# A chunked state-space stage: the output part one unit later, the next step's channels in pairs over the step, the skip term as matmuls

## The chip, the cores and the metric

The program runs on one core of a Trainium2 chip. A core has five engines with instruction streams of their own: TensorE (PE, matmuls; its weight loads are counted apart as PEld), VectorE (DVE), ScalarE (ACT), GpSimd (POOL) and SyncE (SP). They meet through semaphores only. Matmul results land in PSUM banks, from which ACT and DVE read; POOL works from SBUF here. The metric is the device time of the whole program in microseconds, as the median of several runs; the program before takes 3381.83 us (3381.06 to 3383.38 in 3 runs).

## The reference

The program is a small network on x of 2 sequences with 2048 tokens and 256 features. Six stages follow each other: a mixture of experts, attention in a recurrent form, the same mixture of experts again, a second mixture of experts, the state-space stage, and the second mixture once more. Only the state-space stage is touched. Cut to what matters it is:

```python
zxbcdt = layernorm(x) @ W_in.T                     # 512 z, 512 x, 128 B, 128 C, 8 dt
xBC = silu(sum(xp[:, k:k+l, :] * conv_w[:, k] for k in range(4)) + conv_b)   # causal, by channel
xd  = x4 * softplus(dt + dt_bias)                  # 8 heads of 64
cs  = cumsum(-softplus(dt + dt_bias) * exp(A_log)) # in a chunk
L   = where(lower triangle, exp(cs_l - cs_s), 0)
Y_diag = einsum(C, B, L, xd)                       # within the chunk
state  = exp(cs_last) * state + einsum(B, exp(cs_last - cs), xd)
Y_off  = exp(cs) * (C @ state before the chunk)
y   = Y_diag + Y_off + D * x4                      # D * x4 is the skip term
t   = y * silu(z)
x   = x + (t * rsqrt(mean(t * t) + eps) * norm_w) @ W_out.T
```

The state of a sequence passes from chunk to chunk; the two sequences are independent.

## The kernel before, in words

x stays in SBUF as 32 tiles of 128 tokens. The state-space stage, `ssd`, works in chunks of 128 tokens, and one chunk of one sequence is called a unit here. It takes 16 steps j, and a step has two units, b = 0 and 1, one chunk of each sequence. The first and the last step are written out (`peeled`), the 14 between are a loop on every engine with one step in its body. Each engine's order is the order in which its `body` is written; there is no scheduler.

A step works on the chunk j, and at the same time makes the channels of chunk j+1. On TensorE the order is: csT (transposing the cumulative sums, L1580); `chunk_in` of unit 0 (transposes of the convolved x, and the product of B with C); `before` (C times the old state, L1530); `decays` (differences of the cumulative sums for 8 heads in two halves q, L1516 to L1522, two PSUM banks); the same for unit 1; `transpose_x(j+1)`; `within` of unit 0 (score times xd, 16 matmuls, L1540) and `chunk_state` (L1547); `before` of unit 1; all six channel blocks of both units together, `channels(j+1)`, 36 matmuls of 256 columns (L1488); `within` and `chunk_state` of unit 1. Then, for each unit: `transpose_out` (u to uT, L1555), `gates(j+1)` (z for the next chunk, 6 matmuls of 512 columns, L1496), `project_out` (12 matmuls of 256 columns with W_out, L1564). Products in f32 are split into a high and a low part and take three matmuls; the low part is the difference of the PSUM result and its rounded high part.

ACT copies PSUM to SBUF (x_tok L1296, gb L1301, the channels L1259), takes the exponentials of the decays (L1306), the silus of the convolved channels (L1270) and of z (L1276), the squares of u (L1319) and the high part of uT (L1323). Exponentials and silus need different function tables, so each step has two table loads. DVE multiplies xd (L1416), the scores (L1422, decay times gb), Y_off (L1452), the convolution of five of the six blocks (first tap L1377, three more L1381), y plus the within part (L1394), u = y times z (L1400), the state's sum (L1404), the low part uT_lo (L1438), and at last x plus the scaled projection (L1445). POOL makes dx = D * x_tok (L1185), xdd (L1190), y + dx (L1194), the decay of the state (L1196), the convolution of the sixth block (L1165 to L1171) and the inverse root (L1209).

All matmul banks are named `s_ssd_bank` in the rows. A wait such as `at_least(pe, done, n)` holds the engine until a semaphore has the count n.

## Time and profile before

| What | Value |
|---|---|
| Median of 3 runs | 3381.83 us |
| The profiled execution: its own time, its span | 3390.25 us, 3388.1 us |
| Busy in the span: PE, PEld, DVE, ACT, POOL | 77%, 63%, 63%, 35%, 37% |
| State-space stage, 2461.76 to 3119.04 | 657.28 us |
| of that the entry, until csT of the first step | 19.66 us |
| PE busy in the stage | 529.97 us |
| Mean granted clock of PE in the stage | 0.79 |
| What stands before the stage and behind it | 2461.76 us and 269.06 us |

The stage's beginning is the end of the exponentials of its preparation (L1243), its end the last addition to x (L1445). Busy time is the time in which an engine executes; the granted clock is the share of full speed that the throttle gave to TensorE. In the attention stage, of which two rows are shown, a loop pass holds two of 16 periods, and 1024 of the 8192 matmuls of L2404.

### The profile page before, as it was taken

The page shows a single profiled execution, that of the slowest core. Times are in us where ns is not written, and L with a number is a line of the kernel's source. Part 1 is how long each engine was busy: PE and PEld are TensorE (multiplying, and loading weights), DVE is VectorE, ACT ScalarE, POOL GpSimd, SP SyncE. Part 2 cuts the span into 40 slices and gives each one's busy share as a digit, 9 for nine tenths or more (in the row PEclk, how much of TensorE's full clock was granted, in tenths as well). Part 3 has the DMA queues.
Part 4 walks back from the last instruction along what each step waited for, and adds up shares of the span by engine and source line. Part 5 has one row for each costly group of instructions (what it writes and reads, how often), then busy time and mean ns, then how long its engine had stood idle before and what let it go on. Part 6 is the DMA issues. An engine that isn't in the chain of part 4 may idle for free. (4 is left out here: it accounts for less than half of the span.)

```text
span 3388.1 us, 97407 instructions
## 1 busy us (share of the span) xinstructions
PE 2602.2 (77%) x36608; PEld 2144.6 (63%) x36608; DVE 2137.4 (63%) x5216; ACT 1200.8 (35%) x3093; POOL 1240.1 (37%) x1359
## 2 busy tenths in 40 slices
PE   6689973677777777777689971699678887777899
PEld 6677763566666666667677751577556666565676
DVE  4676653866676776635676654686556666665776
ACT  4275542333333333314375541111233333333210
POOL 2124535544444353303124446530244444443000
PEclk9899996888898888877899995799677777777899
DMA  4114441000000000003124442210000000000000
GB/s 148 40 57 141 141 129 39 22 27 17 23 23 23 23 23 17 4 4 100 38 63 141 140 147 73 72 38 1 27 1 0 0 0 0 0 0 26 7 20 26
DMA packets 120864, 154.00 MB, mean 45 GB/s; under 512 B 20362, under 2 KB 102682, under 8 KB 120450
## 3 DMA queue, kind: packets, MB, share of 16 engines
q0 software_dynamic: 26016, 71.08, 7.4%
q1 hardware_dynamic: 94434, 77.07, 7.1%
q8 instruction: 300, 4.92, 0.6%
q14 instruction: 114, 0.93, 0.1%
HBM read 98.01 MB, written 50.07 MB: 44 GB/s over the span
## 5 line engine op out<-in xcount | busy, mean ns | idle before, releaser
L570 POOL DMA_INDIRECT s_ffn_xg<-xn_rows,s_ffn_row_index x286 | 270.7, 946 | 461.1 <-PE s_ffn_xT_ps L761 249.7
L2223 DVE STREAM_TRANSPOSE s_attn_S<-s_attn_o 128x128 f32<-128x128 f32 x256 | 79.0, 309 | 263.0 <-PE s_attn_o L2404 254.9
L2404 PE MATMUL s_attn_o<-s_attn_MQ,s_attn_S 32*32 32x40 f32 x8192 | 153.3, 211 | 98.6 <-issue 62.7
L409 PE MATMUL s_ffn_y_ps<-s_ffn_w_hi,s_ffn_xT_hi 128*128 128x512 f32 x512 | 217.8, 425 | 1.5 <-DVE s_ffn_odd L941 1.5
L195 PE MATMUL s_ffn_xT_ps<-ident,s_ffn_en_xn 128*128 128x128 f32 x256 | 60.3, 324 | 188.7 <-DVE s_ffn_en_xn L164 186.4
L409 PE MATMUL s_ffn_y_ps<-s_ffn_w_lo,s_ffn_xT_hi 128*128 128x512 f32 x512 | 205.2, 401 | 0.0
L409 PE MATMUL s_ffn_y_ps<-s_ffn_w_hi,s_ffn_xT_lo 128*128 128x512 f32 x512 | 204.9, 400 | 0.0
L687 DVE TENSOR_TENSOR s_ffn_exT_lo<-s_ffn_xT_ps,s_ffn_exT_hi 128x256 fp32r<-128x256 f32 x286 | 121.4, 424 | 122.3 <-ACT s_ffn_exT_hi L607 121.4
L2404 PEld LDWEIGHTS s_attn_o<-s_attn_MQ,s_attn_S 32*32 32x32 f32 x8192 | 127.9, 117 | 108.9 <-issue 107.4
L936 DVE SCALAR_TENSOR_TENSOR x<-s_ffn_y_ps,s_ffn_combine,x 128x256 f32<-128x256 f32 x256 | 123.3, 482 | 112.2 <-PE s_ffn_y_ps L409 65.7
L409 PE MATMUL s_ffn_gu_ps<-s_ffn_gu_hi,s_ffn_exT_hi 128*128 x572 | 186.4, 326 | 0.4 <-issue 0.3
L213 ACT COPY s_ffn_en_xT<-s_ffn_xT_ps 128x256 f32<-128x256 f32 x128 | 47.8, 374 | 351.4 <-PE s_ffn_xT_ps L195 351.1
L409 PE MATMUL s_ffn_gu_ps<-s_ffn_gu_lo,s_ffn_exT_hi 128*128 x572 | 162.3, 284 | 0.0
L409 PE MATMUL s_ffn_gu_ps<-s_ffn_gu_hi,s_ffn_exT_lo 128*128 x572 | 162.1, 283 | 0.0
L195 PEld LDWEIGHTS s_ffn_xT_ps<-ident,s_ffn_en_xn 128*128 128x128 f32 x256 | 34.5, 160 | 201.2 <-DVE s_ffn_en_xn L164 101.7
L1883 POOL DMA_INDIRECT s_attn_late_rows<-ys_rows,s_attn_late_index x128 | 126.3, 987 | 49.6 <-issue 36.6
L91 POOL DMA_INDIRECT s_ffn_late_rows<-ys_rows,slot_index x128 | 128.6, 1004 | 38.4 <-issue 37.9
L607 ACT CAST s_ffn_exT_hi<-s_ffn_xT_ps 128x256 fp32r<-128x256 f32 x286 | 107.5, 376 | 87.3 <-PE s_ffn_xT_ps L761 87.0
L1381 DVE SCALAR_TENSOR_TENSOR s_ssd_conv<-s_ssd_xbc,s_ssd_conv_w,s_ssd_conv 128x256 f32<-128x256 f32 x240 | 127.8, 532 | 8.6
L2389 PE MATMUL s_attn_o<-s_attn_Gm,s_attn_v_rows 32*32 32x80 f32 x4096 | 117.0, 253 | 19.6 <-issue 11.4
L409 PEld LDWEIGHTS s_ffn_y_ps<-s_ffn_w_hi,s_ffn_xT_hi 128*128 128x128 f32 x512 | 97.8, 191 | 44.8 <-issue 22.5
L1564 PE MATMUL s_ssd_bank<-s_ssd_wo_hi,s_ssd_uT_hi 128*128 128x256 f32 x128 | 48.3, 378 | 93.5 <-DVE s_ssd_uT_lo L1438 93.5
(392 smaller groups left out, 8556.6 us busy)
## 6 DMA issues: line engine op xcount, KB each, us to landing
ys_rows<-s_ffn_ys SPq DMA_DIRECT2D x286, 128.0 KB, 1.7
xn_rows<-s_ffn_en_xn SPq DMA_DIRECT2D x64, 128.0 KB, 1.7
s_ffn_xg<-xn_rows,s_ffn_row_index POOLq DMA_INDIRECT x286, 2.8
x<-in_L_attn_x_dram SPq DMA_DIRECT2D x4, 1024.0 KB, 9.8
s_ffn_staged<-n_L_ffn_expert_gate_dram SPq DMA_DIRECT2D x16, 256.0 KB, 3.9
s_ffn_staged<-in_L_ffn_expert_up_dram SPq DMA_DIRECT2D x16, 256.0 KB, 4.4
s_ffn_staged<-n_L_ffn_expert_down_dram SPq DMA_DIRECT2D x8, 512.0 KB, 6.3
s_ffn_staged<-in_L_ffn_expert_w_dram SPq DMA_DIRECT2D x16, 256.0 KB, 4.8
```

Source lines behind the costliest of these rows:

```text
L91: self.nc.gpsimd.indirect_dma_start(self.rows[:, t % self.ring, r, :], None, self.pending.rows, bass.IndirectOffsetOnAxis(ap=self.pending. ...
L195: mm = nc.tensor.transpose(self.xT_ps[t % 2][:, k * P:(k + 1) * P], self.xn[:, t % self.RX, k * P:(k + 1) * P], g.ident[:])
L409: mm = nc.tensor.matmul(out, l, r, start=(start and n == 0), stop=(stop and n == 2))
L570: nc.gpsimd.indirect_dma_start(xg[:, i % XG, :], None, xn_rows, bass.IndirectOffsetOnAxis(ap=row_index[:, i:i + 1], axis=0)).then_inc(xg_l ...
L607: nc.scalar.copy(exT_hi[:, j % 2, :], xT_ps[j % 2][:, 0:D]).then_inc(e_xhi, 1)
L687: nc.vector.tensor_tensor(exT_lo[:, j % 2, :], xT_ps[j % 2][:, 0:D], exT_hi[:, j % 2, :].bitcast(F32), ALU.subtract).then_inc(e_xlo, 1)
L936: nc.vector.scalar_tensor_tensor(x[:, t, :], y, c, x[:, t, :], ALU.mult, ALU.add).then_inc(even_done, 1)
L1381: op = nc.vector.scalar_tensor_tensor(conv[:, c], src, w, conv[:, c], ALU.mult, ALU.add)
L1883: nc.gpsimd.indirect_dma_start(late_rows[:, r % 2, b, :], None, pending.rows, bass.IndirectOffsetOnAxis(ap=late_index[:, b, r:r + 1], axis ...
L2223: nc.vector.transpose(S[:], src[:, :, half * STEP + HT:(half + 1) * STEP]).then_inc(S_done, 1)
L2389: mm = nc.tensor.matmul(o_ps[u % 2][h, bg * 2 * STEP:(bg + 1) * 2 * STEP], v_rows[h, par, bg * UT + u, :], Gm[h, u // 2 % 2, u % 2 * BG + ...
L2404: mm = nc.tensor.matmul(o_ps[u % 2][h, at:at + STEP], S[h, bg, :], MQ[h, u // 2 % 2, u % 2, bg, half * STEP:(half + 1) * STEP], start=Fals ...
```

## The change

The work of `ssd` is put in another order and some of it moves to another engine:

- The loop's body has two steps, so that the parity of a step is known in the code; steps 0, 1, 14 and 15 are written out (`units`).
- The output part of unit 0 (`transpose_out`, `project_out`) comes inside unit 1 of the same step, that of unit 1 inside unit 0 of the next step; the addition to x moves along (`finish`). The projection is put into the second decay bank. zs is kept twice.
- The channels of the next chunk come as three pairs of blocks, with B and C first: two pairs in unit 0, the third in unit 1, followed by both gates.
- The skip term is no longer made by POOL (dx, y + dx): four f32 matmuls of a unit, x times a diagonal matrix of D (`skip_diag`, made once by POOL ahead of its weight work), open the bank to which `within` adds.
- The first tap of the convolution is a scaled copy on ACT, from PSUM, for all six blocks, instead of a multiply on DVE (five) and POOL (one). DVE takes the taps of two blocks in turn.
- The state's sum on DVE comes ahead of the product u = y * z. ACT orders its work by units, with `square` of unit 0 ahead of the copies of unit 1.

The core of the diff:

```diff
+        def units(eng, body):
+            pairs = (steps - 3) // 2
+            body(0, 0, True, False)
+            body(1, 1, False, False)
+            with eng.Fori(0, pairs) as two:
+                for odd in range(2):
+                    body(two * 2 + 2 + odd, odd, False, False)
+            for j in range(2 + 2 * pairs, steps):
+                body(j, j % 2, False, j == steps - 1)
...
+            for c in range(XB):
+                nc.gpsimd.tensor_tensor(heads(skip_diag[:, c, :]), heads(g.ident[:]), d_skip[:, 2 * c:2 * c + 2]
+                                        .unsqueeze(2).broadcast_to([P, 2, HD]), ALU.mult)
...
+                for i, c in enumerate(PAIRS[f]):
+                    at_least(act, xs_done, (m - 1) * CB + ORDER.index(c) + 1)
+                    op = nc.scalar.activation(conv[:, c].rearrange("p b n -> p (b n)"), ps[:, i * B * P:(i + 1) * B * P],
+                                              ACT.Copy, scale=conv_w[:, c, PAD:PAD + 1])
+                op.then_inc(pair_got[f], 1)
...
                 if not last:
                     x_high(j + 1)
-                    take_channels(j + 1)
...
+                decays(j, 0)
+                if not first:
+                    u_high(j * B - 1, 1)
                 if not last:
+                    take_pair(j + 1, 0)
+                    take_pair(j + 1, 1)
+                square(j * B, 0)
+                chunk(j, 1)
+                decays(j, 1)
+                u_high(j * B, 0)
+                if not last:
+                    take_pair(j + 1, 2)
+                    conv_silu(j + 1, ORDER[:4])
                     for b in range(B):
-                        z_silu(j + 1, b)
+                        z_silu(j + 1, 1 - par, b)
+                    conv_silu(j + 1, ORDER[4:])
...
+            def skip_and_before(j, b):
+                n = j * B + b
+                at_least(pe, y_done, n)
+                for c in range(XB):
+                    nc.tensor.matmul(yd_ps[:, c * P:(c + 1) * P], xs[:, c, b, :], skip_diag[:, c, :], start=(c == 0),
+                                     stop=False, skip_group_check=True)
+                at_least(pe, state_done, n)
+                nc.tensor.matmul(yo_ps[:], xs[:, XB + 1, b, :], state[:, b, :], start=True, stop=True).then_inc(before_put, 1)
...
                 for q in range(2):
-                    at_least(pe, decay_got[q], j * (3 - q) + b + 1 - q)
+                    at_least(pe, decay_got[q], n)
+                    if q == 1:
+                        at_least(pe, out_got, n - 1)
...
                 chunk_in(j, 0)
-                before(j, 0)
-                pe.wait_ge(decay_got[0], j * 3 + 1)
-                decays(j, 0)
-                chunk_in(j, 1)
-                decays(j, 1)
                 if not last:
                     transpose_x(j + 1)
+                skip_and_before(j, 0)
+                pe.wait_ge(csT_got, j + 1)
+                decays(j, 0)
+                if not first:
+                    transpose_out(j * B - 1, 1, j * B + 1)
+                if not last:
+                    channels(j + 1, 0)
+                    channels(j + 1, 1)
                 within(j, 0)
                 chunk_state(j, 0)
-                before(j, 1)
+                if not first:
+                    project_out(j * B - 1, 1, j * B + 1)
+                chunk_in(j, 1)
+                skip_and_before(j, 1)
+                decays(j, 1)
+                transpose_out(j * B, 0, j * B + 2)
                 if not last:
-                    channels(j + 1)
+                    channels(j + 1, 2)
+                    for b in range(B):
+                        gates(j + 1, b)
                 within(j, 1)
                 chunk_state(j, 1)
-                for b in range(B):
-                    transpose_out(j, b)
-                    if not last:
-                        gates(j + 1, b)
-                    project_out(j, b)
-            peeled(pe, steps, body)
+                project_out(j * B, 0, j * B + 2)
+            units(pe, body)
```

On TensorE, in the loop's body before, the end of unit 1 and the output part of unit 0 (L1555 is `transpose_out`, L1496 the gates, L1564 `project_out`):

```order
L1540 MATMUL s_ssd_bank<-s_ssd_xd,s_ssd_score 128x64 x8
L1547 MATMUL s_ssd_bank<-s_ssd_xdd,s_ssd_gb 128x512
L1555 MATMUL s_ssd_bank<-ident,s_ssd_u 128x128 x4
L1493 REGISTER_ALU
L1496 MATMUL s_ssd_bank<-s_ssd_wz_hi,s_ssd_xT_hi 128x512
L1496 MATMUL s_ssd_bank<-s_ssd_wz_lo,s_ssd_xT_hi 128x512
L1496 MATMUL s_ssd_bank<-s_ssd_wz_hi,s_ssd_xT_lo 128x512
...
L1559 REGISTER_ALU
L1564 MATMUL s_ssd_bank<-s_ssd_wo_hi,s_ssd_uT_hi 128x256
L1564 MATMUL s_ssd_bank<-s_ssd_wo_lo,s_ssd_uT_hi 128x256
L1564 MATMUL s_ssd_bank<-s_ssd_wo_hi,s_ssd_uT_lo 128x256
```

On TensorE, in the changed loop's body, unit 0 of its first step (L1578 is the end of the decays, L1603 `transpose_out` of the unit before, L1532 the channels, L1588 `within`, L1596 `chunk_state`, L1612 `project_out`):

```order
L1578 MATMUL s_ssd_bank<-s_ssd_csT,s_ssd_pick_row 128x128 x4
L1600 REGISTER_ALU
L1603 MATMUL s_ssd_bank<-ident,s_ssd_u 128x128 x4
L1532 MATMUL s_ssd_bank<-s_ssd_xT_hi,s_ssd_wx_hi 128x256
L1532 MATMUL s_ssd_bank<-s_ssd_xT_lo,s_ssd_wx_hi 128x256
L1532 MATMUL s_ssd_bank<-s_ssd_xT_hi,s_ssd_wx_lo 128x256
...
L1584 ISA
L1588 MATMUL s_ssd_bank<-s_ssd_xd,s_ssd_score 128x64 x8
L1596 MATMUL s_ssd_bank<-s_ssd_xdd,s_ssd_gb 128x512
L1612 MATMUL s_ssd_bank<-s_ssd_wo_hi,s_ssd_uT_hi 128x256
L1612 MATMUL s_ssd_bank<-s_ssd_wo_lo,s_ssd_uT_hi 128x256
L1612 MATMUL s_ssd_bank<-s_ssd_wo_hi,s_ssd_uT_lo 128x256
```

Before, six gate matmuls stand between the transposes of u and the projection; now 24 channel matmuls, `within` and `chunk_state` stand there, and the u is that of the unit before.

On DVE, in the loop's body before, unit 1's sum, product and state, then the low part of uT (L1438) for unit 0 ahead of three blocks of convolution (L1377, L1381), and the addition to x (L1445):

```order
L1394 TENSOR_TENSOR s_ssd_y<-s_ssd_bank,s_ssd_y 128x512
L34 REGISTER_ALU
L1400 TENSOR_TENSOR s_ssd_u<-s_ssd_y,s_ssd_zs 128x512
L1402 REGISTER_ALU
L1404 TENSOR_TENSOR s_ssd_state<-s_ssd_bank,s_ssd_state 128x512
L1438 TENSOR_TENSOR s_ssd_uT_lo<-s_ssd_bank,s_ssd_uT_hi 128x512
L1370 REGISTER_ALU
L34 REGISTER_ALU
L1377 TENSOR_SCALAR s_ssd_conv<-s_ssd_xbc,s_ssd_conv_w 128x256
L1380 ISA
L1381 SCALAR_TENSOR_TENSOR s_ssd_conv<-s_ssd_xbc,s_ssd_conv_w,s_ssd_conv 128x256
...
L1445 SCALAR_TENSOR_TENSOR x<-s_ssd_bank,s_ssd_u_rstd,x 128x256
```

On DVE, in the changed loop's body, the end of unit 0 and the beginning of unit 1 in its first step (L1460 the sum, L1463 the state, L1468 the product, L1422 the addition to x of the unit before, L1430 xd, L1437 Y_off, L1406 a tap):

```order
L1460 TENSOR_TENSOR s_ssd_y<-s_ssd_bank,s_ssd_y 128x512
L1463 TENSOR_TENSOR s_ssd_state<-s_ssd_bank,s_ssd_state 128x512
L1468 TENSOR_TENSOR s_ssd_u<-s_ssd_y,s_ssd_zs 128x512
L1419 REGISTER_ALU
L1422 ISA
L1422 SCALAR_TENSOR_TENSOR x<-s_ssd_bank,s_ssd_u_rstd,x 128x256
L1427 REGISTER_ALU
L1430 ISA
L1430 TENSOR_TENSOR s_ssd_xd<-s_ssd_x_tok,s_ssd_dt 128x512
L1437 REGISTER_ALU
L1437 TENSOR_TENSOR s_ssd_y<-s_ssd_bank,s_ssd_from_start 128x512
L1406 SCALAR_TENSOR_TENSOR s_ssd_conv<-s_ssd_xbc,s_ssd_conv_w,s_ssd_conv 128x256 x2
```

The state's sum now stands ahead of the product, the addition to x follows it for the unit before, and no first tap is left.

## Rows read from the trace of the kernel before

**Rows 1.** Source view of L1289: durations in ns, first and last start.
```profile
L1289 ACT CAST s_ssd_csT<-s_ssd_bank x16: 356/366/366, 2481.4 to 3095.1; 40x256 fp32r<-40x256 f32 x16
```

**Rows 2.** Windows of the stage: us, busy of PE, PEld, DVE, ACT, POOL, granted clock.
```profile
2685.54:2723.85 38.31, 29.65 (x166) 22.93 (x165) 25.66 (x42) 15.15 (x29) 18.65 (x24) 0.90 0.00 0
2723.85:2767.46 43.61, 36.85 (x166) 27.83 (x165) 25.00 (x42) 15.25 (x30) 18.05 (x24) 0.70 0.00 0
2521.56:3095.07 573.51, 465.60 (x2298) 355.41 (x2297) 354.57 (x574) 212.79 (x407) 256.83 (x336) 0.79 0.00 0
3095.07:3119.04 23.97, 18.96 (x110) 13.45 (x108) 12.94 (x19) 8.31 (x16) 12.61 (x12) 1.00 0.00 1
```

**Rows 3.** Waits of TensorE in the 14 steps: total us, times, longest.
```profile
PE s_ssd_bank L1564 <- DVE s_ssd_uT_lo L1438: 84.6, 28, 5.9
PE s_ssd_bank L1530 <- DVE s_ssd_state L1404: 23.3, 14, 2.6
```

**Rows 4.** Timeline of TensorE at full clock: start us, duration us, instructions.
```profile
2769.00 0.50 PE L1516 MATMUL s_ssd_bank<-s_ssd_drop_row,s_ssd_csT 40*128 40x512 f32 x1
...
2771.74 0.66 PE L1505 MATMUL s_ssd_bank<-ident,s_ssd_xs 128*128 128x128 f32 x4
2772.24 0.39 PE L1508 MATMUL s_ssd_bank<-s_ssd_xs 128*128 128x128 f32 x2
2772.46 0.27 PE L1509 MATMUL s_ssd_bank<-ident,s_ssd_xs 128*128 128x128 f32 x1
...
2788.01 1.89 PE L1540 MATMUL s_ssd_bank<-s_ssd_xd,s_ssd_score 128*128 128x64 f32 x16
...
2790.65 0.60 PE L1555 MATMUL s_ssd_bank<-ident,s_ssd_u 128*128 128x128 f32 x4
2791.01 0.48 PE L1496 MATMUL s_ssd_bank<-s_ssd_wz_hi,s_ssd_xT_hi 128*128 128x512 f32 x1
...
2792.26 0.40 PE L1496 MATMUL s_ssd_bank<-s_ssd_wz_hi,s_ssd_xT_lo 128*128 128x512 f32 x1
...
2793.10 0.28 PE L1564 MATMUL s_ssd_bank<-s_ssd_wo_lo,s_ssd_uT_hi 128*128 128x256 f32 x1
...
2794.42 0.60 PE L1555 MATMUL s_ssd_bank<-ident,s_ssd_u 128*128 128x128 f32 x4
```

**Rows 5.** Timeline of ACT and DVE in the same step.
```profile
2770.61 1.28 ACT L1306 ACT_TABLE_LOAD   x1 [1.71 <-PE s_ssd_bank L1522]
...
2772.53 1.29 DVE L1422 TENSOR_TENSOR s_ssd_score<-s_ssd_decay,s_ssd_gb 128x512 f32<-128x512 f32 x2 [2.15 <-ACT s_ssd_decay L1306]
...
2774.94 3.21 DVE L1422 TENSOR_TENSOR s_ssd_score<-s_ssd_decay,s_ssd_gb 128x512 f32<-128x512 f32 x2
```

**Rows 6.** Groups by line, 14 steps: operation, count | busy us, mean ns | idle.
```profile
L1270 ACT ACTIVATE s_ssd_xs<-s_ssd_conv,s_ssd_conv_b 128x256 f32<-128x256 f32 x84 | 41.2, 506 | 89.5 <-DVE s_ssd_conv L1381 89.3
...
L1377 DVE TENSOR_SCALAR s_ssd_conv<-s_ssd_xbc,s_ssd_conv_w 128x256 f32<-128x256 f32 x70 | 33.3, 476 | 31.6 <-ACT s_ssd_xbc L1259 31.6
...
L1301 ACT COPY s_ssd_gb<-s_ssd_bank 128x256 f32<-128x256 f32 x28 | 10.9, 390 | 0.7
```

**Rows 7.** Groups by line, POOL, 2300 to 2470 us.
```profile
L1134 POOL TENSOR_TENSOR s_ssd_wz_lo<-s_ssd_w_in,s_ssd_wz_hi 128x1024 fp32r<-128x1024 f32 x1 | 2.3, 2349 | 12.4 <-ACT s_ssd_wo_hi L1229 12.4
```

**Rows 8.** Windows of a busy stretch and the one behind it.
```profile
2808.37:2811.79 3.42, 3.42 (x17) 2.14 (x17) 0.64 (x1) 1.56 (x2) 1.13 (x2) 1.00 0.00 0
2811.79:2828.85 17.06, 16.28 (x54) 11.47 (x52) 8.75 (x11) 3.34 (x7) 6.49 (x6) 0.50 0.00 0
```

**Rows 9.** Timeline of TensorE at half clock, decays of unit 1.
```profile
2812.68 0.79 PE L1516 MATMUL s_ssd_bank<-s_ssd_drop_row,s_ssd_csT 40*128 40x512 f32 x1
...
2817.47 1.11 PE L1473 MATMUL s_ssd_bank<-ident,s_ssd_xn 128*128 128x128 f32 x4
```

**Rows 10.** Timeline of TensorE in attention: a pass's end, inside a pass.
```profile
836.13 0.75 PE L2404 MATMUL s_attn_o<-s_attn_MQ,s_attn_S 32*32 32x40 f32 x32 [3.65 <-issue]
...
1014.38 0.61 PE L2404 MATMUL s_attn_o<-s_attn_MQ,s_attn_S 32*32 32x40 f32 x32 [2.95 <-DVE s_attn_S L2223]
```

More of the change, by code:

```diff
@@ L1139, in pick_cs @@
             def pick_cs(j):
[L1141 removed]
+                apart(g, pool, csT_put, j)
                 for b in range(B):
@@ L1211, in body @@
                 if not last:
                     pick_cs(j + 1)
-            peeled(pool, steps, body)
+                    carry(j + 1)
+            units(pool, body)
+            inverse_rms(steps * B - 1, 1)
         @block.scalar
@@ new lines, in scores @@
+            def scores(j, b):
+                n = j * B + b
+                dve.wait_ge(gb_got, n + 1)
+                for q in range(2):
+                    dve.wait_ge(decay_got[q], n + 1)
+                    at_least(dve, within_put, n - 1)
+                    nc.vector.tensor_tensor(score[:, b, q * QH:(q + 1) * QH, :], decay[:, q],
+                                            gb[:, b, 0:P].unsqueeze(1).broadcast_to([P, QH, P]),
+                                            ALU.mult).then_inc(score_done, 1)
@@ L1457, in _ @@
+                scale_in(j, 1)
+                off_diagonal(j, 1)
+                if not last:
+                    convolve(j + 1, (0, 1))
+                scores(j, 1)
+                u_low(j * B, 0)
+                if not last:
+                    convolve(j + 1, (2, 3))
+                gated(j, par, 1)
+            units(dve, body)
+            finish(steps - 1, 0)
+            u_low(steps * B - 1, 1)
+            finish(steps - 1, 1)
         @block.tensor
```

449 lines of the change are left out of this document (224 added, 225 removed).

## The prediction

> **What bounds the kernel now.** I read the windows of the state-space stage first, then the starts of its steps, the waits of TensorE there, the granted clock inside a step, and last the single matmuls. The change touches only this stage, so everything outside it is taken as unchanged.
>
> The copy of the cumulative sums (L1289) runs once a step, 16 times from 2481.4 to 3095.1 us [rows 1]: 15 steps in 613.7 us, 40.9 us each. From the last of these to the stage's end are 23.97 us [rows 2]. TensorE is the busiest engine, 465.60 of the 573.51 us of 14 steps, against 354.57 for DVE, 256.83 for POOL and 212.79 for ACT, but it is not always at work: in the same stretch it waits 84.6 us for uT_lo (L1564, 28 times) and 23.3 us for the state (L1530, 14 times) [rows 3], 107.9/14 = 7.7 us a step. The reader sees in the first of these rows that the output projection stands right behind what it needs: transpose, a copy on ACT, a subtraction on DVE, then the matmuls, twice in each step.
>
> Second, the clock. The two steps shown take 38.31 us at a granted clock of 0.90 and 43.61 us at 0.70 [rows 2]. The clock has two levels, 2.4 and 1.2 GHz (1.00 and 0.50), so half speed took 0.20 of the first (7.7 us) and 0.60 of the second (26.2 us). TensorE is busy 29.65 us in the one and 36.85 in the other: 7.20 us more for 18.5 us more of half clock, 0.39 us lost per microsecond. Without any half clock a step's matmuls would fill 29.65 − 7.7 × 0.39 = 26.7 us. With the mean clock of 0.79 (half speed 42% of the time, 17.2 us, 6.7 lost) the step is 26.7 + 7.7 + 6.7 = 41.1, against 40.9 measured. So three things make up a step: 26.7 of matmuls, 7.7 of waits, 6.7 of half clock.
>
> **The change, part by part.** *Order of the output part.* Each unit's transposes and projection move behind other matmuls: between transpose_out and project_out now stand the 24 matmuls of two channel pairs, within and chunk_state (unit 1), or the third pair, both gates, within and chunk_state (unit 0). The row of uT_lo shows at most 5.9 us of waiting, 3.0 on the mean; with 24 matmuls at 0.12 (eleven of that shape from 2793.10 to 2794.42 [rows 4]) = 2.9, plus within and chunk_state, 2.6 (2788.01 to 2790.65 [rows 4]), 5.5 us now lie there, and for unit 0 it is 12 × 0.12 + 2 × 1.5 (six gate matmuls at 0.25, from 2791.01 to 2792.26 [rows 4]) + 2.6 = 7.0. That wait goes. The state's also: between the state's sum and the next use of it by that unit lies a whole unit of matmuls, and `before` of unit 1, which waited, now comes a unit later than the sum of unit 0. I cost both at 0; what could be late next are two links.
>
> *Link A, decays to within, unit 0.* The decays start at 2769.00, ACT's table load for the exponentials starts at 2770.61 and takes 1.28, and DVE has both scores at 2772.53 + 1.29 = 2773.82: 4.8 us after the start of the decays [rows 4, 5]. Matmuls to cover it after the change: decays 2.74 (2769.00 to 2771.74), transpose_out 0.36 (2790.65 to 2791.01) and 2.9 of channels = 6.0. Slack 1.2 us. The scores took 3.21 instead of 1.29 the second time [rows 5]; then the chain is 6.7 and within is 0.7 late.
>
> *Link B, last pair to the next step's chunk_in.* ACT has two scaled copies at 0.39, a table load at 1.28, and a copy, two z silus and six silus at 0.51 [rows 5, 6], 4.6 together: 6.7 us, somewhat more since three of the nine are twice as wide. TensorE has gates 3.0, within and chunk_state 2.6, project_out 12 × 0.12 = 1.4: 7.0. Slack about 0, and a lateness of a fraction of a microsecond is likely.
>
> *Waits that are new.* The projection now uses the second decay bank, so the second half of the next unit's decays waits until DVE has added the output to x, one operation on 256 columns (about 0.48, as L1377 of that width [rows 6]); queued behind it on TensorE is all of that unit. Between the two stand on TensorE at least four skip matmuls (0.9) and half of the decays (1.4), so it is costed at 0; if DVE comes late by one of its longest operations there (1.6, half of the 3.21), it would show as 0 to 1.6 a unit. On ACT the squares of unit 0 stand ahead of the copies for unit 1, so that a late product with the gate would hold back x_tok, and with it the scores of unit 1; in between TensorE has project_out and chunk_in, and I cost it at 0 within link A's bound.
>
> *Skip term.* POOL loses two multiplies and two additions per step, which TensorE did not wait for directly; TensorE gains 8 f32 matmuls of 128x128. The nearest is L1508, same shape and type: 2772.24 to 2772.46, 0.22 each [rows 4], 1.8 us a step. Bounds: 0.9 if they went at the 0.12 of the 256-wide matmuls above, 3.1 if all stood at half clock (8 × 0.22 × 1.75, the ratio worked out under (a)). I take 1.8, the row's own.
>
> *Convolution.* DVE loses five first taps per step (L1377, 476 ns [rows 6]), 2.4 us; ACT gains six scaled copies of 128x256 from PSUM, 6 × 0.39 (L1301, a copy of that shape from PSUM) = 2.3, at the upper end 6 × 0.51 (L1270) = 3.0 [rows 6]. After it DVE has 354.57/14 − 2.4 = 22.9 us a step, ACT 212.79/14 + 2.3 = 17.5, POOL under its 18.3: all below TensorE's 28.5, so this costs nothing beyond links A and B.
>
> *Entry and tail.* Four products on POOL ahead of its weight work: 128x1024 takes it 2.35 us, so 128x128 is some 0.3 each, beside an idle time of 12.4 us before that row [rows 7]; I take 0, at most 1.2. The tail gains an output part and two units' skip: 24.0 + 1.8 + 1.8, I take 28.
>
> *Sum.* A step has 26.7 + 1.8 = 28.5 of matmuls and 0.5 for link B: 29.0. Half clock I take at 0: the falls that the trace shows come where TensorE stood idle, and with the waits gone it never stands long. That is the boldest step, since one row speaks against it: from 2808.37 to 2811.79 TensorE is busy all 3.42 us, and still the stretch behind it (2811.79 to 2828.85, 16.28 of 17.06 us busy) is at 0.50 [rows 8]; the idle time lay earlier. The first of the 15 steps has no previous output, 29.0 − 1.8 = 27.2. Steps: 27.2 + 14 × 29.0 = 433.2 instead of 613.7, −180.5; tail +4.0; −176.5 in all. The profiled execution took 3390.25 us (span 3388.1), so 3214; the runs' median, 3381.83, stands 8.4 below it, so **3205 us**. Alone it has the range 3182 (a step of 27.6, no link late and the skip at its lower bound: 15 × 1.4 = 21 less, and 2 less in the tail) to 3235 (a step of 31, 14 × 2.0 = 28 more).
>
> **Rivals.**
> (a) *The clock stays as it is.* For it: a fully busy stretch at half clock [rows 8]. Against it: the tail runs at 1.00 with 5 us idle [rows 2]. Half-clock decays take 2812.68 to 2817.47, 4.79 for 2.74 [rows 4, 9], 1.75 times; a step wholly at half would be 28.5 × 1.75 = 49.9. At the present 42%: 1/(0.58/28.5 + 0.42/49.9) = 34.8, 5.8 more × 14 = 81: 3286. Chance 0.15.
>
> (b) *The loop's end costs a stall.* The body now holds two steps, twice the 331 matmuls and weight loads of one ([rows 2]: 166 + 165) and 16 skip matmuls with theirs, some 690. In the attention stage TensorE stands 3.65 us, with no releaser named, at the end of a loop pass, and 2.95 us at a like border inside a pass, for DVE [rows 10]: the loop's end alone costs between 0.7 and 3.65. The present loop of the state-space stage shows no such gap. Six passes at 3.65, and after each up to 17 us of half clock (6.6 lost), are 22 to 62, I take 40: 3245. Chance 0.13. The Trainium skill ("Runtime: NRT & Kernel Launch", section "Instruction fetch mechanics") says that a branch taken to a target outside the engine's current two-page window waits for a fetch of that page; it gives TensorE room for 2048 instructions and a page 256. By the first figure the new loop would still fit (3205), by two pages it would not, while the old one does (3245); attention's 3.65 us agrees with the rule, but cannot tell the two apart, since its pass (1024 matmuls of L2404 alone) is longer than 2048 with the weight loads.
>
> (c) *A link is late.* If POOL's multiplies fall on the scores in every unit, link A is 0.7 late twice, 1.5 a step, and one more fall of the clock in two steps loses 17 × 0.39/2 = 3.3: 33.8, 14 × 4.8 = 67 more: 3272. For it: 1.29 against 3.21 us for the same scores, the slow ones beside POOL's work [rows 5]. Against it: POOL loses four of its 512-wide operations in every step. Chance 0.12. The Trainium skill ("SBUF — State Buffer", section "Who interferes with whom") has this as a rule: a DVE instruction with two inputs in SBUF contends with a GpSimd instruction that reads SBUF. The trace agrees, with these two durations.
>
> (d) *Slower.* If the dense stream of matmuls itself held the clock down, every step would be 49.9 + 0.5: 15 × 21.4 = 321 more than the forecast: 3526. It decides from where the steps cost as much as now, (613.7 − 4)/15 = 40.6: at a share s of half clock with 1/40.6 = (1 − s)/29.0 + s/50.4, s = 0.67. The slowest step now has 0.60. Chance 0.03.
>
> (e) *Nothing is gained*, since what the new order hides another wait of the same length replaces: against it stand the three other engines, none above 23 us a step. Chance 0.02, 3382.
>
> **How the numbers follow.** Forecast 0.55 (3205), (b) 0.13, (c) 0.12, (a) 0.15, (d) 0.03, (e) 0.02. The range takes in the forecast's own from 3182 and reaches over (b) and (c) to 3275, which holds 0.8; (a) and what is above stay out. Beyond 0.2%, about what can be told from no change here: faster 0.95, same 0.02, slower 0.03.
>
> **What would show it.** Starts of the cumulative sums' copy 29 us apart; no wait of TensorE for uT_lo or the state; a granted clock near 1.00 through the stage; 0.22 us between the skip's matmuls; waits for the scores or for the silus under 1 us a step; no gap of TensorE at the loop's end every second step. A clock near 0.8 with few waits would make (a) right, a gap without releaser every 58 us (b), waits for the scores (c). A step over 31 us refutes the forecast.

## The result, and the profile after

The changed kernel takes 3207.74 us in the median of 4 runs (3201.3 to 3208.96), the kernel before 3382.61 (4 runs): a ratio of 0.9475 (95% interval 0.9456 to 0.9493), 174.9 us less. Forecast were 3205 and 176.5 less. The profiled execution of the changed kernel is its fastest run, 3201.3 us, with a span of 3199.5.

The copy of the cumulative sums, the row that answers to [rows 1], in the source view of its new line:

```profile
L1334 ACT CAST s_ssd_csT<-s_ssd_bank x16: 356/366/366, 2467.8 to 2895.5; 40x256 fp32r<-40x256 f32 x16
```

15 steps in 427.7 us, 28.5 each, instead of 613.7. The windows that answer to [rows 2] are the entry, an ordinary step, one with a fall of the clock, all 15 steps, and the tail (us, busy time and count of PE, PEld, DVE, ACT and POOL, granted clock):

```profile
2449.97:2467.75 17.78, 12.10 (x58) 10.53 (x59) 9.66 (x20) 9.33 (x20) 6.49 (x11) 0.69 0.01 2
2554.72:2582.68 27.96, 27.92 (x183) 22.48 (x182) 20.79 (x37) 17.04 (x35) 13.98 (x19) 1.00 0.01 2
2582.68:2612.03 29.35, 29.31 (x181) 23.87 (x180) 20.43 (x37) 17.04 (x36) 13.99 (x19) 0.94 0.00 0
2467.75:2895.45 427.70, 427.03 (x2684) 344.98 (x2683) 306.86 (x536) 255.31 (x523) 209.36 (x283) 0.97 0.00 0
2895.45:2927.90 32.45, 28.83 (x142) 22.27 (x140) 13.11 (x21) 9.44 (x19) 6.83 (x10) 0.79 0.00 1
```

TensorE is busy 427.03 of 427.70 us. The view of TensorE's waits, which had two rows [rows 3], has none for these 15 steps: no wait for uT_lo and none for the state. The granted clock is 0.97 instead of 0.79. Below TensorE stand DVE with 20.5 us a step, ACT with 17.0 and POOL with 14.0. What waits are left stand in the tail (view of waits there: total us, times, longest):

```profile
PE s_ssd_bank L1588 <- DVE s_ssd_score L1446: 1.7, 2, 0.8
PE s_ssd_bank L1612 <- issue: 1.4, 1, 1.4
```

The stage takes 17.78 + 427.70 + 32.45 = 477.9 us, 179.4 less than the 657.3 before. What stands ahead of the stage was 11.8 us shorter in this execution than in the one profiled before, and the end 2.5 us longer, with the same code but for the four products on POOL; so the spans differ by 188.6, and the medians by 174.9.

Rows of the timeline of TensorE in the step with the fall show where the time is that the forecast didn't have (start, duration, instruction):

```profile
2584.51 1.02 PE L1563 MATMUL s_ssd_bank<-s_ssd_state,s_ssd_xs 128*128 128x512 f32 x2
2585.46 0.49 PE L1572 MATMUL s_ssd_bank<-s_ssd_drop_row,s_ssd_csT 40*128 40x512 f32 x1
2585.88 0.50 PE L1574 MATMUL s_ssd_bank<-s_ssd_later,s_ssd_ident_r 128*128 128x512 f32 x1
...
2588.20 0.89 PE L1603 MATMUL s_ssd_bank<-ident,s_ssd_u 128*128 128x128 f32 x4
...
2589.32 0.41 PE L1532 MATMUL s_ssd_bank<-s_ssd_xT_hi,s_ssd_wx_lo 128*128 128x256 f32 x1
2589.53 0.41 PE L1532 MATMUL s_ssd_bank<-s_ssd_xT_hi,s_ssd_wx_hi 128*128 128x256 f32 x1
...
2592.02 0.28 PE L1532 MATMUL s_ssd_bank<-s_ssd_xT_hi,s_ssd_wx_hi 128*128 128x256 f32 x1
2592.14 0.28 PE L1532 MATMUL s_ssd_bank<-s_ssd_xT_lo,s_ssd_wx_hi 128*128 128x256 f32 x1
```

From 2585.46 to 2588.20 are one unit's decays, at full clock, with no idle time around. Behind them the channels start 0.21 us apart, and from 2592.02 on 0.12 us again: some 3.4 us at half clock (granted clock 0.56 from 2588.20 to 2592.10) behind a stretch in which TensorE never stood. Six of the 15 steps have such a fall, each behind the decays of unit 0; it costs a step 1.4 us (29.35 against 27.96). Behind the other 24 decays of these steps the clock stays up.

### The profile page after: what moved, and what is told of

Same layout as the page of the kernel before. It is cut to its first block and busy times, and to the rows that moved or that the text cites. A ratio compares the mean times of both kernels' runs of the same rounds, so it can differ in the third digit from the quotient of the medians.

```text
span 3199.5 us, 97159 instructions
## 1 busy us (share of the span) xinstructions
PE 2532.5 (79%) x36864; PEld 2108.9 (66%) x36864; DVE 2063.7 (65%) x5136; ACT 1232.4 (39%) x3189; POOL 1168.9 (37%) x1283
## 5 line engine op out<-in xcount | busy, mean ns | idle before, releaser
L1406 DVE SCALAR_TENSOR_TENSOR s_ssd_conv<-s_ssd_xbc,s_ssd_conv_w,s_ssd_conv 128x256 f32<-128x256 f32 x240 | 121.8, 561 | 27.8 <-ACT s_ssd_conv L1276 26.6
L2393 PE MATMUL s_attn_proj<-s_attn_xT_hi,s_attn_w_hi 128*128 128x256 f32 x384 | 106.3, 360 | 17.5 <-ACT s_attn_k_raw L2002 5.8
```

The source lines that it names most:

```text
L1406: nc.vector.scalar_tensor_tensor(conv[:, c], xbc[:, c, :, k:k + P], conv_w[:, c, k:k + 1], conv[:, c], ALU.mult, ALU.add).then_inc(conv_do ...
L2393: mm = nc.tensor.matmul(out, w[:, k, n, cols], v[:, k, :].rearrange("p (b t) -> p b t", b=B), start=(c == 0), stop=(c == len(parts) - 1))
```

## The experiments

The ratios below are against the kernel before on the same chip; times differ from chip to chip, so ratios and the stage's windows are compared, not the medians.

### e4: the projection at once

```diff
                     transpose_out(j * B - 1, 1, j * B + 1)
+                    project_out(j * B - 1, 1, j * B + 1)
...
-                    project_out(j * B - 1, 1, j * B + 1)
...
                 transpose_out(j * B, 0, j * B + 2)
+                project_out(j * B, 0, j * B + 2)
...
-                project_out(j * B, 0, j * B + 2)
```

> The changed kernel with project_out right behind transpose_out of the same unit, both at the place of the transposes, so that the matmuls between them are gone; all other order kept. Theory (waits and the half clock behind them are what the change took away): TensorE waits about 2.2 us for uT_lo in each unit, 4.4 a step, and the clock falls behind the waits, 0.3 to 0.4 of the time: steps of 36 to 39 us, 3330 to 3385, clock of the stage 0.80 to 0.85. Rival (half clock does not come from the waits): steps of 32.5 us, 3275, at a clock near 0.97.

Ratio 0.9988 (0.997 to 1.0005): the whole gain is gone, although the rest of the change stands. Window of the 15 steps, and the waits in it:

```profile
2483.97:3082.22 598.25, 494.11 (x2679) 398.14 (x2677) 307.89 (x534) 254.94 (x524) 209.27 (x283) 0.81 0.00 0
```

```profile
PE s_ssd_bank L1612 <- DVE s_ssd_uT_lo L1453: 92.4, 29, 4.4
PE s_ssd_bank L1517 <- DVE s_ssd_xn L1386: 7.4, 14, 0.6
```

A step takes 39.9 us, TensorE waits 92.4/15 = 6.2 us of it for uT_lo, and the clock is 0.81. The theory had 36 to 39 us with 4.4 of waits: its size was too small, its kind was right, and the rival with a clock near 0.97 falls. What the change gains comes from the matmuls between the transposes of u and their projection.

### e3, e1, e2: the moves between engines undone

e1 puts the skip term back on POOL (`dx`, `y + dx`, as in the kernel before; `within` opens its bank itself), e2 the first tap back on DVE and POOL, e3 both.

```diff
# e1
+                nc.gpsimd.tensor_tensor(heads(dx[:, b, :]), heads(x_tok[:, b, :]),
+                                        d_skip[:].unsqueeze(2).broadcast_to([P, H, HD]), ALU.mult).then_inc(dx_done, 1)
...
+                nc.gpsimd.tensor_tensor(y[:, b, :], y[:, b, :], dx[:, b, :], ALU.add).then_inc(skip_done, 1)
...
-                for c in range(XB):
-                    nc.tensor.matmul(yd_ps[:, c * P:(c + 1) * P], xs[:, c, b, :], skip_diag[:, c, :], start=(c == 0),
-                                     stop=False, skip_group_check=True)
# e2
-                    op = nc.scalar.activation(conv[:, c].rearrange("p b n -> p (b n)"), ps[:, i * B * P:(i + 1) * B * P],
-                                              ACT.Copy, scale=conv_w[:, c, PAD:PAD + 1])
...
+                    nc.vector.tensor_scalar(conv[:, c], xbc[:, c, :, PAD:PAD + P], conv_w[:, c, PAD:PAD + 1], None, ALU.mult
+                                            ).then_inc(vfirst, 1)
```

> The changed kernel with the skip term back on POOL (dx and y + dx), nothing else undone. Theory (TensorE is the bound, a step is its matmuls): the 8 skip matmuls of a step, 8 x 0.22 = 1.8 us, go, 16 steps: about 28 us less than the changed kernel, 3180, starts of steps some 26.2 us apart. Rival (taking the work off POOL is what lets the new order run): the scores or the gated product come late, steps of 28 us or more and waits of TensorE for DVE of over 1 us a step, 3205 or more.

> The changed kernel with the first tap of the convolution back on DVE (five blocks) and POOL (one), nothing else undone. Theory (TensorE is the bound, the others have room): DVE gets 2.4 us a step more and ACT 2.9 less, no change, 3208 within 5. Rival (link B, from the last channel pair to the next step's transposes, has no slack and DVE's part of it is the longer): the last two blocks are 0.9 us later in every step, up to 15 us more, 3223, with a wait of TensorE in front of the transposes of the convolved x.

> Both moves between engines undone: skip term on POOL, first tap on DVE and POOL; only the order, the pairs and the loop of two steps are left of the change. Theory: steps of about 26.2 us, 3180, as with the skip on POOL alone. Rival (order and unloading work only together): DVE with some 23 us a step and POOL with some 20 run into each other, scores late by 0.7 us twice a step and falls of the clock, steps of 29 to 33 us, 3220 to 3285.

Ratios: e1 0.9433 (0.9408 to 0.9459), e2 0.9464 (0.9435 to 0.9494), e3 0.9486 (0.9463 to 0.9509). Windows of the steps of e1, e2 and e3, in this order (columns as above):

```profile
2488.92:2903.41 414.49, 412.43 (x2444) 328.43 (x2443) 350.17 (x536) 255.62 (x524) 288.48 (x343) 0.94 0.00 0
```

```profile
2481.07:2898.17 417.10, 416.57 (x2684) 339.88 (x2683) 318.41 (x611) 222.17 (x433) 228.57 (x298) 0.99 0.00 0
```

```profile
2489.41:2916.70 427.29, 408.08 (x2444) 322.95 (x2443) 369.48 (x610) 225.18 (x433) 302.87 (x358) 0.96 0.00 0
```

With the skip on POOL the steps are 414.5 instead of 427.7 us: 13 of the 27 us that its matmuls take come back (the intervals of the two ratios just meet). TensorE's waits in e1 come to 1.4 us, but the clock is 0.94 instead of 0.97. The first theory's mechanism holds, its sum does not (27.6 us a step, not 26.2): the falls behind the decays come twelve times instead of six. Why they come more often is not shown. In e2 the ratio does not change, as expected; the steps are 10 us shorter in this execution, for fewer falls (two, clock 0.99) and for shorter gates (see e12). In e3, the order alone, waits appear that neither part has:

```profile
PE s_ssd_bank L1595 <- DVE s_ssd_score L1456: 12.1, 11, 1.6
PE s_ssd_bank L1527 <- DVE s_ssd_xn L1390: 7.1, 13, 0.6
```

19 us, while the matmuls are 27 us less than in the changed kernel. The steps take 28.5 us: the theory (26.2) falls, and of the rival the late scores are there, but at 0.8 us a step and not at its 29 to 33 us. So the order alone brings 0.9486, and the moves between engines together bring nothing more that the intervals can tell from it.

### e11: the skip on TensorE in the old order

```diff
+                at_least(pe, yd_got, n)
+                for c in range(XB):
+                    nc.tensor.matmul(yd_ps[:, c * P:(c + 1) * P], xs[:, c, b, :], skip_diag[:, c, :], start=(c == 0),
+                                     stop=False, skip_group_check=True)
                 at_least(pe, state_done, j * B + b)
```

with `dx` and `y + dx` taken from POOL.

> The kernel before with the skip term alone moved to TensorE: four f32 matmuls a unit ahead of the product with the old state; POOL has no dx and no y + dx. Theory (a gain comes only from order): TensorE gets 1.8 us a step, of which the 0.9 of unit 1 lie beside its wait for the state, so 0.9 to 1.8 us a step, 14 to 29 us slower, ratio 1.004 to 1.009. Rival (unloading POOL shortens the chain to the projection): y + dx is gone from it and scores run at their faster rate, 1 to 2 us a step less, ratio 0.99 to 0.997.

Ratio 0.9903 (0.9882 to 0.9924). The theory falls; the size is the rival's. Window of the 15 steps, and the waits in it:

```profile
2477.06:3055.05 577.99, 485.55 (x2700) 388.52 (x2699) 342.06 (x613) 228.80 (x436) 193.57 (x300) 0.87 0.00 0
```

```profile
PE s_ssd_bank L1567 <- DVE s_ssd_uT_lo L1437: 89.6, 30, 5.8
PE s_ssd_bank L1533 <- DVE s_ssd_state L1403: 2.9, 10, 0.3
```

The wait for the state, 23.3 us in 14 steps before [rows 3], is 2.9 now; that for uT_lo is as long as it was. POOL's queue is not what the state's sum had waited for: in neither kernel does the view of DVE's waits have a row in which the sum or the y ahead of it waits for POOL. What changed there is DVE's own time, as the rival has it for the scores (43.4 us in the 15 steps instead of 64.7, and xd 20.6 instead of 31.2), and 0.9 us of skip matmuls now lie ahead of each product with the old state. How the two share the 20 us is not shown. The larger part is the clock: 0.87 instead of 0.79 in the steps, with TensorE busy 32.4 us a step instead of 33.3 [rows 2] although it has 1.8 us more to do; why the clock is higher, no run shows. In the old order the move of the skip paid for itself; in the new one, without these waits, e1 shows that it costs.

### e5, e7, e8: decays on 128 rows

The falls behind the decays pointed at them. Their matmuls use 40 rows (`CS`); here the tables and the cumulative sums are padded with zeros to 128, with the same columns and the same count of matmuls: e5 in e1, e7 in the kernel before, e8 in the changed kernel.

```diff
-    CS = 40
+    CS = 128
...
-    head_row = np.zeros((40, 8, P), np.float32)
+    head_row = np.zeros((128, 8, P), np.float32)
```

> The changed kernel with the skip term on POOL, and the decays' tables and cumulative sums padded with zeros from 40 to 128 rows, so that the same matmuls with the same columns use all rows. In the kernel with the skip on POOL alone, 53.6 us of its 414.5 us of steps are at half clock though TensorE does not stand, and each fall stands right behind a whole unit's decays. Theory (the clock falls behind decays because most of their matmuls use 40 rows): the falls inside the steps go, steps of 26.2 to 26.7 us instead of a mean of 27.6, 15 to 20 us less: 3185. Rival (the falls have to do with where the decays stand, or with how they alternate small matmuls, not with rows): no change within 5 us of 3204.

> The kernel before with the decays padded to 128 rows, nothing else changed. Theory (in the kernel before too the longest stretch at half clock, 17.1 us in every two steps, begins behind a unit's decays with TensorE busy, while the others begin behind waits): that stretch goes or shortens, the granted clock of the stage rises from 0.79 to about 0.88, 16 steps lose 0.39 x 17.1 / 2 = 3.3 us each at most: 30 to 53 us less, a ratio of 0.985 to 0.991. Rival (all falls come from the waits): no change.

> The changed kernel (skip term on TensorE) with the decays padded from 40 to 128 rows, nothing else. From the run with the skip on POOL and 128 rows: a unit's decays take 2.2 instead of 2.7 us and the product with the old state ahead of them 0.5 instead of 0.95, some 2 us a step, and no fall of the clock stood behind decays any more. Theory (both hold here, TensorE is still the bound, and the cover of the scores, 2.2 + 0.4 + 2.9 = 5.5 us, still exceeds their chain): steps of 25.5 to 26 us, no half clock inside the steps, stage 435 to 445 us, 35 to 45 us less than the changed kernel: 3165 to 3172. Rival (with shorter decays the scores come late, as in that run): waits for the scores of 1 to 2 us a step and falls behind them, 3180 or more.

Ratios: e5 0.9421 (0.9401 to 0.9442), e7 0.9882 (0.9859 to 0.9904), e8 0.9325 (0.9307 to 0.9343). Steps and tail of e8, and what TensorE waits for in the tail:

```profile
2477.61:2861.60 383.99, 383.32 (x2682) 335.47 (x2682) 297.04 (x536) 252.40 (x523) 213.98 (x283) 1.00 0.00 0
2861.60:2885.90 24.30, 20.41 (x142) 17.10 (x140) 13.23 (x21) 9.15 (x19) 7.40 (x10) 1.00 0.00 1
PE s_ssd_bank L1588 <- DVE s_ssd_score L1446: 1.9, 2, 1.0
```

Behind the first 3 us, which belong to the entry, no half clock is left; the steps are 25.6 us each, as the theory has it, and TensorE's view has no wait in them. Its timeline at the place that was shown above of the changed kernel (product with the old state, decays, transposes of u):

```profile
2607.50 1.02 PE L1563 MATMUL s_ssd_bank<-s_ssd_state,s_ssd_xs 128*128 128x512 f32 x2
2607.96 0.80 PE L1572 MATMUL s_ssd_bank<-s_ssd_drop_row,s_ssd_csT 128*128 128x512 f32 x1
2608.60 0.40 PE L1574 MATMUL s_ssd_bank<-s_ssd_later,s_ssd_ident_r 128*128 128x512 f32 x1
2608.83 0.56 PE L1578 MATMUL s_ssd_bank<-s_ssd_csT,s_ssd_pick_row 128*128 128x128 f32 x4
...
2610.14 0.62 PE L1603 MATMUL s_ssd_bank<-ident,s_ssd_u 128*128 128x128 f32 x4
```

The product with the old state takes 0.46 us to the next start (2607.50 to 2607.96), where it took 0.95; the decays 2.18 (2607.96 to 2610.14), where they took 2.74. `later`, a matmul that had 128 rows all along, takes 0.23 instead of 0.43. So the cost stands at the change between the two kinds, on matmuls beside the narrow ones too: 1.05 us a unit, 2.1 a step, 31 of the 43.7 us by which the steps are shorter. Six falls of the clock at 1.4 us are 8 more; what is left, 4 us, has no row of its own here. The weight loads show the same place: in the 15 steps of the changed kernel those of the decays stand, with no releaser named, for (total us, times, longest)

```profile
PEld s_ssd_bank L1572 <- issue: 23.3, 30, 1.3
PEld s_ssd_bank L1578 <- issue: 14.6, 60, 0.2
PEld s_ssd_bank L1574 <- issue: 14.5, 60, 0.2
```

and in e8 for 7.2 (L1572) and 7.2 us (L1574), with no row for L1578: 38 us less.

In the kernel before (e7) the window and the waits are:

```profile
2469.34:3037.98 568.64, 421.00 (x2460) 351.24 (x2459) 380.45 (x613) 226.46 (x437) 278.68 (x360) 0.86 0.00 0
```

```profile
PE s_ssd_bank L1564 <- DVE s_ssd_uT_lo L1438: 90.0, 30, 5.9
PE s_ssd_bank L1530 <- DVE s_ssd_state L1404: 52.9, 15, 3.6
```

The clock rises from 0.79 to 0.86, and in its trace no fall is left behind a stretch without standing; those left stand behind waits. The ratio is inside the theory's range; the decays' own shortening is in it too. The wait for the state grows from 23.3 us in 14 steps to 52.9 in 15; that TensorE reaches it earlier would explain it. e5, with the skip on POOL, gains nothing over e1 (0.9433) that the intervals can tell, since a wait takes the gain back:

```profile
PE s_ssd_bank L1588 <- DVE s_ssd_score L1449: 23.8, 28, 2.4
```

There the decays are shorter and the scores stand beside POOL's work (1.02 us each on the mean, 0.68 in the changed kernel); the eight falls that e5 still has inside its steps stand behind these waits, of 1.25 to 1.41 us.

### e6: the decays in two pieces

```diff
-                decays(j, 0)
-                if not first:
-                    transpose_out(j * B - 1, 1, j * B + 1)
+                decays(j, 0, 0)
                 if not last:
                     channels(j + 1, 0)
+                decays(j, 0, 1)
+                if not first:
+                    transpose_out(j * B - 1, 1, j * B + 1)
+                if not last:
                     channels(j + 1, 1)
```

and likewise the third pair in unit 1, in the kernel e1.

> The changed kernel with the skip term on POOL, and one pair of channel blocks (12 matmuls of 256 columns) put between the two halves of a unit's decays; no other change. Theory (the fall needs a whole unit's decays in one piece): the falls inside the steps go too, but the scores of unit 0 have less cover and may be late by 0.5 us a step: 3185 to 3200. Rival (falls come from elsewhere, at intervals of their own): 53 us of half clock as before, 3205 or more.

Ratio 0.958 (0.9555 to 0.9604, two runs), slower than e1. Both expectations miss: half clock neither goes nor stays, it grows from 53 us of the steps in e1 to some 89. The channels now come before their low part and their bank are ready, waits that e1 did not have:

```profile
PE s_ssd_bank L1535 <- DVE s_ssd_xT_lo L1396: 12.4, 12, 1.1
PE s_ssd_bank L1543 <- ACT s_ssd_conv L1278: 7.6, 15, 0.5
```

Whether decays in two pieces without a wait would hold the clock up is not settled by it; e8 made it needless.

### e9: POOL behind the scores

e5 with POOL's `y + dx` and its decay of the state behind the unit's scores, and with the bank given free early as in e12.

```diff
-                pool.wait_ge(off_done, n + 1)
+                if between is not None:
+                    between()
+                pool.wait_ge(score_done, 2 * n + 2)
                 pool.wait_ge(dx_done, n + 1)
                 nc.gpsimd.tensor_tensor(y[:, b, :], y[:, b, :], dx[:, b, :], ALU.add).then_inc(skip_done, 1)
```

> The changed kernel with the skip term on POOL, 128 rows, POOL's y + dx and state decay behind the unit's scores instead of beside them, and the last pair's bank free after the first copy (the scaled copies read SBUF). Theory (the scores were late, 23.8 us of waits in the 15 steps, because they ran beside POOL's work, 2.44 us for two against 1.28): scores of unit 0 take 1.3 us, the wait goes or falls under 6 us, steps of 24.5 to 25.5 us: 3150 to 3165. Rival (DVE with 23.8 us a step is the bound now, whatever POOL does): steps stay at 26 to 27 us, 3175 or more.

Ratio 0.9351 (0.9326 to 0.9375). The wait for the scores falls from 23.8 to 4.5 us and the clock in the steps is 1.00, as the theory has it; but the steps end at 25.8 us, with waits spread over DVE and ACT:

```profile
PE s_ssd_bank L1521 <- DVE s_ssd_xn L1390: 11.8, 14, 0.9
PE s_ssd_bank L1589 <- DVE s_ssd_score L1450: 4.5, 13, 0.8
```

A further 5.3 us of waits are for ACT (L1290). TensorE is busy 365.68 of 387.68 us there: it is no longer the only bound, and without the skip's matmuls this kernel is no faster than e8 or e12 with them.

### e10: matmuls in the tail's gaps

```diff
+            def fill():
+                for k in range(14):
+                    nc.tensor.matmul(proj_ps[0][:, 0:2 * P], wx_hi[:, 0, 0:P], xT_hi[:, 0].rearrange("p b n -> p (b n)"),
+                                     start=True, stop=True)
```

in the last step, where the channels stand in the others.

> The changed kernel with 14 matmuls of 256 columns that nobody reads, in the last step at the two places where the channels stand in the others (1.7 us each), so that TensorE does not stand for the scores there. Theory (the two stretches of half clock in the tail, 6.8 us each, stand behind the waits of 0.83 and 0.82 us for the scores together with the decays ahead of them): the matmuls themselves take 0.8 us more than the waits, the falls go or move, and the tail is 2 to 5 us shorter than 32.45. Rival (the falls belong to the decays alone): tail about 1.7 us longer, with both falls.

One run, 3204.29 us, cannot tell a difference of this size; the window of the tail can:

```profile
2902.99:2930.40 27.41, 25.44 (x170) 20.30 (x168) 13.11 (x21) 9.33 (x19) 6.83 (x10) 1.00 0.00 1
```

27.41 us instead of 32.45, at a clock of 1.00 instead of 0.79, with 28 more matmuls: the theory holds. Each wait of 0.83 us behind a unit's decays had come with a fall of the clock. But such a wait is not enough for one: the tail of e8, shown above, waits twice for the scores too, 0.95 us each, and its clock is 1.00. There the decays ahead of the wait are on 128 rows. So the falls of the tail went when either was taken away, the wait (e10) or the narrow matmuls ahead of it (e8).

### e12: the bank given free early

e8 with the scaled copies reading ACT's first copy in SBUF, so that a pair's bank is free behind that copy.

```diff
-                nc.scalar.copy(xbc[:, lo:lo + 2, :, PAD:], ps[:].rearrange("p (c b n) -> p c b n", c=2, b=B))
+                nc.scalar.copy(xbc[:, lo:lo + 2, :, PAD:], ps[:].rearrange("p (c b n) -> p c b n", c=2, b=B)
+                               ).then_inc(pair_got[f], 1)
+                act.wait_ge(pair_got[f], m + 1)
...
-                    op = nc.scalar.activation(conv[:, c].rearrange("p b n -> p (b n)"), ps[:, i * B * P:(i + 1) * B * P],
-                                              ACT.Copy, scale=conv_w[:, c, PAD:PAD + 1])
-                op.then_inc(pair_got[f], 1)
+                    op = nc.scalar.activation(conv[:, c], xbc[:, c, :, PAD:], ACT.Copy, scale=conv_w[:, c, PAD:PAD + 1])
+                op.then_inc(tap_got[f], 1)
```

> The kernel e8 with the bank of a channel pair given free behind ACT's first copy, the scaled copies reading that copy in SBUF. In the changed kernel the twelve gate matmuls take 3.08 us a step from start to start, against 2.78 where ACT makes no scaled copies (e2), and no row names a wait. Theory (the second gate stands for ACT's two scaled copies of the last pair, 0.3 us a step): gates 2.78, steps 25.3 instead of 25.6, 4 to 5 us less than e8, ratio 0.931. Rival (the gates are slowed by something else, or ACT's work behind is later by the same): no change.

Ratio 0.931 (0.9287 to 0.9333); against the 0.9325 of e8 this is within the intervals, but the steps' window is 4.4 us shorter than e8's. The gates of the changed kernel (first row, the first gate's last and the second gate's first matmul, and `within`), then those of e12:

```profile
2604.45 0.39 PE L1540 MATMUL s_ssd_bank<-s_ssd_wz_hi,s_ssd_xT_hi 128*128 128x512 f32 x1
...
2605.60 0.39 PE L1540 MATMUL s_ssd_bank<-s_ssd_wz_hi,s_ssd_xT_lo 128*128 128x512 f32 x1
2606.03 0.51 PE L1540 MATMUL s_ssd_bank<-s_ssd_wz_hi,s_ssd_xT_hi 128*128 128x512 f32 x1
...
2607.53 1.56 PE L1588 MATMUL s_ssd_bank<-s_ssd_xd,s_ssd_score 128*128 128x64 f32 x13
```

```profile
2583.64 0.39 PE L1542 MATMUL s_ssd_bank<-s_ssd_wz_hi,s_ssd_xT_hi 128*128 128x512 f32 x1
...
2584.80 0.39 PE L1542 MATMUL s_ssd_bank<-s_ssd_wz_hi,s_ssd_xT_lo 128*128 128x512 f32 x1
2585.03 0.40 PE L1542 MATMUL s_ssd_bank<-s_ssd_wz_hi,s_ssd_xT_hi 128*128 128x512 f32 x1
...
2586.43 1.89 PE L1590 MATMUL s_ssd_bank<-s_ssd_xd,s_ssd_score 128*128 128x64 f32 x16
```

In the changed kernel the second gate starts 0.43 us behind the last matmul of the first, in e12 0.23: 3.08 us become 2.79 in all. The view of TensorE's waits has no row for it, and the expectation took it that no row names it; but the waits of its weight loads name it, in the changed kernel's 15 steps:

```profile
PEld s_ssd_bank L1540 <- ACT s_ssd_conv L1276: 7.1, 15, 0.5
```

L1276 is the scaled copies. e8 has the same row with 6.9 us, and e12 and e2 have none: the cause is the theory's. e12 is the fastest kernel here, 3139.98 us: 0.931 of the kernel before, where the change alone has 0.9475.

## Why the prediction was right, and where it was not

*What bounds the kernel.* The split into 26.7 us of matmuls, 7.7 of waits and 6.7 of half clock held: the waits are at none, half clock is down to 6% of the time (0.97 granted) from 42%, and an ordinary step has 27.9 us where matmuls with the skip were put at 28.5. The matmuls were over by 0.6: 27.9 less the 1.8 of the skip is 26.1.

*The output part.* The wait for uT_lo went, and e4 shows that the whole gain hangs on it.

*The state's wait* went too, but e11 shows that it also goes, to 2.9 us, in the old order, which the prediction did not name: with POOL's `dx` and `y + dx` taken away and the skip's matmuls ahead of the product.

*Links A and B.* Link A had its slack of 1.2 us: no wait for the scores in the steps, and 0.83 in the tail, where the 2.9 us of channels are not there to cover it. The fast scores helped, a term the prediction had only in rival (c). Their rows before and after (tile view: minimum, median, maximum in ns):

```profile
L1422 DVE TENSOR_TENSOR s_ssd_score<-s_ssd_decay,s_ssd_gb x64: 683/916/1762, 2486.3 to 3103.8; 128x512 f32<-128x512 f32 x64
```

```profile
L1446 DVE TENSOR_TENSOR s_ssd_score<-s_ssd_decay,s_ssd_gb x64: 676/684/694, 2474.9 to 2915.6; 128x512 f32<-128x512 f32 x64
```

With POOL's `dx` and `y + dx` gone every score takes 0.68 us (0.91 on the mean in e1, which has them back); that is 1.7 of the 2.4 us by which DVE's 20.5 us a step stand below the 22.9 forecast. The rule of the Trainium skill ("SBUF — State Buffer", section "Who interferes with whom") that was weighed under (c) agrees: with POOL's work taken from beside the scores (here, and for most of them in e9) they run at their fast rate. Link B was costed at 0.5 us; no wait stood at the transposes. What stood was 0.3 us a step at the second gate, a wait on ACT's scaled copies that no part of the prediction had. The group of these copies on ACT in the 15 steps (busy us, mean ns | idle):

```profile
L1276 ACT ACTIVATE s_ssd_conv<-s_ssd_bank,s_ssd_conv_w 128x256 f32<-128x256 f32 x90 | 38.0, 478 | 0.0
```

They take 478 ns each, nearer to the upper bound of 506 than to the 390 that was taken, and stand ahead of the bank's release.

*Skip term.* 8 × 0.22 = 1.8 us is what it takes. That POOL's share was worth nothing to TensorE was wrong in the old order (e11), and in the new one e1 got back only 13 of the 27 us, most of the rest having gone to falls of the clock.

*Half clock at 0.* This step was named the boldest, and its reason failed. Falls do not come only behind standing: the row that spoke against it, 3.42 us busy and the fall behind [rows 8], was a unit's decays, and six steps of the changed kernel have the same. It cost little here, 1.4 us in each of the six, because a fall lasts some 3.4 us; in the row before the half clock went on for 17.06 us, with TensorE busy 16.28 of them, and what ends it so much sooner here is not shown.

*Tail.* 28 us were forecast, 32.45 measured: two waits of 0.83 us for the scores and a fall of the clock behind each, 5.0 us by e10. This is the term that was most mis-sized; the steps, 427.7 where 433.2 were forecast, went the other way by about as much. That the time came out within 3 us is therefore luck in part: 0.6 us too much for a step's matmuls and 0.5 for a link B that did not come stood against the falls of the clock and the tail. (The upper end of the forecast's own range, 3235, is 3233 by its own sum; nothing hangs on it.)

*Rivals.* (a) and (d): the clock is 0.97; refuted. (b): no stall at the loop's end, TensorE is busy 427.03 of 427.70 us over six passes. A pass has some 720 matmuls and weight loads (2684 + 2683 in 15 steps). By the figure of 2048 instructions of the Trainium skill ("Runtime: NRT & Kernel Launch", section "Instruction fetch mechanics") such a loop still fits in TensorE's memory, and the trace agrees with that reading; a stall by the other, two pages, is not seen on this engine. (c): not in the changed kernel, but in e5, where it cost 23.8 us. (e): refuted.

## What to carry to other kernels

Put a full unit of other matmuls between a result that must pass two engines and the matmuls that need it; undoing that one placement (e4) took back all that the change had gained. A move of work to the engine that is the bound can still pay where it shortens what other engines do ahead of a wait (e11), and stops paying once the waits are gone (e1): try it in the order in which it will run. When a gap is filled, look at the clock behind it and at the shape of the matmuls in front: a wait of 0.83 us behind matmuls on 40 rows came with a fall of the clock, and filling the wait (e10) or padding the rows (e8) took the fall away. Read the waits of the weight loads as well as those of the matmuls: the one that e12 removed stands only there.

## What the hardware showed that was not expected

The granted clock can fall behind a stretch in which TensorE never stood, when that stretch is a unit's decays on 40 rows: in the steps it did so behind 6 of 30 such stretches in the changed kernel and 12 of 30 in e1. With the same matmuls on 128 rows no such fall was left in the steps of five kernels (e5, e7, e8, e9, e12); those left in e5 and e7 stand behind waits. Matmuls on 40 rows also slow the full ones beside them: 0.43 against 0.23 us for 512 columns, 0.95 against 0.46 for the f32 product ahead of them. The Trainium skill ("TensorEngine Tiling (Array Packing)", section "Key Properties") says that a change of the tiling mode, not only of the tile, drains TensorE; the 0.2 to 0.5 us a change seen here agree with it, if matmuls on 40 rows run in another mode than those on 128, which no run here shows. Whether it is the mode, the count of rows or the longer time of the decays (2.74 against 2.18 us) that lowers the clock, and why only some of the decays bring a fall, no run here tells apart. Padding both ways is two numbers in the code, and was worth 1.2% in the kernel before and 1.6% in the changed one.
